# A bound on the index of the row gathers in a masked graph layer pair

### What does this kernel compute?

```python
def _layernorm(x, axis=-1, eps=1e-05): ...
def _L0(input, A, h0, y):                     # first layer
    adj = A * (y @ y.T)                       # only neighbours of the same class count
    row_l1 = jnp.maximum(jnp.sum(jnp.abs(adj), axis=1, keepdims=True), 1e-12)
    return 0.9 * ((adj / row_l1) @ input) + 0.1 * h0
def _L1(x, adj, weight, bias):                # second layer
    support = jnp.concatenate([x, adj @ x], axis=1)
    return jax.nn.relu(support @ weight + bias)

h = jnp.maximum(_layernorm(x), 0.0)
x = x + _L0(h, adj, h0, y)
h = jnp.maximum(_layernorm(x), 0.0)
x = x + _L1(h, adj, weight, bias)
```

### What was edited?

Gathers that fill a slot for the second time or later get a bound on their index. An index above the bound moves nothing, and the slot keeps what it held there. The bound is the last adjacency half row (or the last node row), so it excludes both the index N of unfilled places and the label rows, which are already in the slot. What the first three (four for node rows) groups gather is as before. A factor `filled`, 1 for a listed place and 0 for an unfilled one, is multiplied into the second layer norm's gain, so that stale rows give zero.

```diff
+        filled = sb("filled", [P, LISTED])
...
@@ finish_list
+                    nc.vector.tensor_scalar(filled[0:G, at:at + n], listed[0:G, at:at + n], float(N), None, ALU.is_lt)
...
@@ invert_tile
                     link(nc.vector.reciprocal(gain[0:G, 0:1], spread[0:G, 0:1]))
+                    link(nc.vector.tensor_tensor(gain[0:G, 0:1], gain[0:G, 0:1], filled[0:G, g:g + 1], ALU.mult))
...
+                def skipping(again, last_row):
+
+                    return {"bounds_check": last_row, "oob_is_err": False} if again else {}
...
@@ gather_raw
                     nc.gpsimd.indirect_dma_start(raw[:, g % SLOTS, h * HALF:(h + 1) * HALF], None, half_rows,
-                                                 bass.IndirectOffsetOnAxis(half_index[:, h, g:g + 1], 0)
-                                                 ).then_inc(raw_in[g % SLOTS][h], 16)
+                                                 bass.IndirectOffsetOnAxis(half_index[:, h, g:g + 1], 0),
+                                                 **skipping(g >= SLOTS, HALVES * N - 1)).then_inc(raw_in[g % SLOTS][h], 16)
...
@@ gather_node
                     nc.gpsimd.indirect_dma_start(node[0:G, g % NODE_SLOTS, G:NODE], None, node_rows,
-                                                 bass.IndirectOffsetOnAxis(index[0:G, g:g + 1], 0)
-                                                 ).then_inc(node_in[g % NODE_SLOTS], 16)
+                                                 bass.IndirectOffsetOnAxis(index[0:G, g:g + 1], 0),
+                                                 **skipping(g >= NODE_SLOTS, N - 1)).then_inc(node_in[g % NODE_SLOTS], 16)
```

### What does the profiler show before the change?

The page is one execution under the profiler, slowest core; times in us unless marked ns, Lnnn a source line. Parts: engine busy times, 40 slices in busy tenths (PEclk is TensorE's granted clock), DMA queues, the critical chain, the costliest instruction groups (busy, mean ns, idle before and its releaser), DMA issues.

```text
span 263.8 us, 5609 instructions; the slowest of 8 cores (255.8 to 263.8 us)
## 1 busy us (share of the span) xinstructions
PE 200.8 (76%) x2076; PEld 159.9 (61%) x2076; DVE 192.9 (73%) x502; ACT 162.5 (62%) x311; POOL 143.7 (54%) x153
## 2 busy tenths in 40 slices
PE   1954492978996789997679689876988888889830
PEld 0310272756895677785568578765876766768530
DVE  3079999797467999789377678898498858516891
ACT  2062856856903958597479479876877857858200
POOL 7000539689881487579476477767567747110100
PEclk9985589599979999999799799999799979979955
DMA  6999999969999977899999999999999999600010
GB/s 171 265 315 324 304 331 317 338 209 288 218 279 308 318 323 245 240 259 265 341 314 308 310 315 285 316 328 302 313 344 312 306 347 301 179 3 2 0 50 6
DMA packets 8768, 67.92 MB, mean 257 GB/s; under 512 B 1089, under 2 KB 1346, under 8 KB 3330
## 3 DMA queue, kind: packets, MB, share of 16 engines
q0 software_dynamic: 6256, 50.35, 61.7%
q1 hardware_dynamic: 2482, 17.18, 20.6%
HBM read 67.20 MB, written 0.33 MB: 256 GB/s over the span
## 4 chain that ended last, share of the span: by engine, by line
PE 28%; DMA 25%; DVE 22%; POOL 13%; issue 9%; SPq 1%; POOLq 0%; ACT 0%; DVEq 0%; ACTq 0%
DMA x_all<-node_rows,index 16%; PE psum L452 10%; DMA ring<-at_own 8%; PE psum L362 7%; DVE junk L762 6%; POOL raw L969 5%; PE psum L436 4%; DVE masked_own L688 4%; POOL x_all L978 3%; PE psum L351 3%; POOL x L989 3%; DVE stats L665 2%; PE psum L460 2%; DVE row_hot L717 2%; POOL second L997 1%
## 5 line engine op out<-in xcount | busy, mean ns | idle before, releaser
L452 PE MATMUL psum<-first,masked 125*128 125x257 f16 x680 | 110.0, 286 | 3.7 <-ACT masked L572 3.7
L572 ACT ACTIVATE masked<-psum,minus_one 125x448 fp8e4<-125x448 f32 x170 | 100.2, 634 | 19.6 <-PE psum L436 18.6
L762 DVE SCALAR_TENSOR_TENSOR junk<-raw 112x1250 fp8e4<-112x1250 f32 x68 | 101.2, 1504 | 3.8 <-ACT junk L549 3.8
L452 PEld LDWEIGHTS psum<-first,masked 125*128 125x128 fp8e4 x680 | 61.7, 103 | 10.7 <-ACT masked L572 4.2
L436 PE MATMUL psum<-moving,raw 128*128 128x112 bf16 (+1 forms) x680 | 64.2, 219 | 2.1 <-ACT ring L622 1.7
L436 PEld LDWEIGHTS psum<-moving,raw 128*128 128x128 bf16 (+1 forms) x680 | 53.9, 105 | 9.9 <-ACT ring L622 2.3
L969 POOL DMA_INDIRECT raw<-adj_rows,half_index x34 | 41.7, 1227 | 18.9 <-issue 14.2
L978 POOL DMA_INDIRECT x_all<-node_rows,index x17 | 28.3, 1662 | 12.5 <-PE psum L436 10.6
L362 PE MATMUL psum<-first,masked_own 125*128 125x128 f16 (+1 forms) x400 | 31.8, 238 | 3.5 <-POOL first L946 3.0
L351 PE MATMUL psum<-raw 96*128 96x512 bf16 (+1 forms) x80 | 21.1, 354 | 15.9 <-DVE masked_own L688 15.9
L362 PEld LDWEIGHTS psum<-first,masked_own 125*128 125x128 fp8e4 x400 | 28.0, 108 | 7.8 <-issue 5.4
(11 more groups left out here) (129 smaller groups left out, 215.4 us busy)
## 6 DMA issues: line engine op xcount, KB each, us to landing
ring<-at_own SPq DMA_DIRECT2D x5, 1562.5 KB, 23.3
raw<-at_own SPq DMA_DIRECT2D x2, 1562.5 KB, 37.8
x_all<-x_nodes SPq DMA_DIRECT2D x4, 640.0 KB, 27.4
at_keep<-at_own SPq DMA_DIRECT2D x1, 1562.5 KB, 11.5
raw<-y_t SPq DMA_DIRECT2D x1, 625.0 KB, 5.7
raw<-adj_rows,half_index POOLq DMA_INDIRECT x34
x<-h_own SPq DMA_DIRECT2D x1, 320.0 KB, 37.8
ring<-y_nodes SPq DMA_DIRECT2D x1, 320.0 KB, 11.9
```

Source lines behind the costliest of these rows:

```text
L452: last = nc.tensor.matmul(sum_ps[g % 2][:, 0:SUM], masked[0:ROWS, n % MASKED, b * G:b * G + P], first[0:ROWS, j, :], start=j == 0, stop=j ...
L572: nc.scalar.activation(masked[0:ROWS, n % MASKED, 0:GROUP], bank_of("group", n)[0:ROWS, 0:GROUP], ACT.Relu, bias=minus_one[0:ROWS], satura ...
L762: nc.vector.scalar_tensor_tensor(out=junk[0:G, k % 2 * PART:(k % 2 + 1) * PART], in0=entries, scalar=1.0, in1=entries, op0=ALU.is_equal, o ...
```

### How long did it take before?

| | before |
|---|---|
| time, median of 3 runs | 264.85 us (263.48 to 264.95) |
| the profiled execution's own time | 265.54 us |
| its span on the slowest core | 263.8 us |
| spans of the 8 cores | 255.8 to 263.8 us |
| PE / DVE / ACT / POOL busy | 200.8 / 192.9 / 162.5 / 143.7 us |
| moved by DMA | 67.92 MB, mean 257 GB/s |
| granted TensorE clock, by core | 0.881 to 0.907 |

### What did the forecast say?

The prediction took the gathers to bound the kernel from about 120 to 232 us. From 265 us it took 13 us for twelve periods and 3 us for the last wait, and added 1 us for the multiply: 250 us, range 241 to 262.

### Faster or slower?

Faster: a run takes 3.1% less time than it did.

| | before | changed |
|---|---|---|
| time, median of 4 runs | 264.17 us | 258.02 us (256.25 to 260.04) |
| ratio to before | 1 | 0.9694, 95% interval 0.963 to 0.9758 |
| later session, 7 and 5 runs | 262.74 us | 255.95 us, ratio 0.9735 (0.9715 to 0.9755) |
| the profiled execution's own time | 265.54 us | 256.25 us |
| its span on the slowest core | 263.8 us | 254.5 us |

The change makes the kernel 2.7 to 3.1% faster. That is the forecast direction and about half of the forecast size (250 us, 5.7%). The medians count every run, the ratios only those in which no die ran late, so 258.02 over 264.17 is not the ratio shown.

The account below looks back on a forecast made before the run.

Parts of the forecast that it names:

- The bound: From about 120 to 232 us the gathers bind the kernel: DMA share 0.98 to 1.01, node gathers landing after 10.9 and 10.5 us.
- 16 of 128 rows are 1.0 us a group: Skipping 16 of 128 adjacency rows in 14 groups takes 0.32 MB from each, worth 1.0 us each.
- Twelve periods of 1.1 us: Twelve group periods, each falling from 9.4 to about 8.3 us, give 13 us.
- its strongest way to the other side: Bounded gathers cost GpSimd more, or skipped rows lie on few engines; POOL binds at 10.5 us a period, 275 us; slower 0.10.
- a costlier gather on GpSimd: In the slower case, 1.5 us more per issue, three issues a group, makes POOL the bound at about 10.5 us a period.
- The engines' own floor of 8.3 us a group: ACT's masks, DVE's checks and PE's about 8 us a group let the period fall only from 9.4 to about 8.3 us.
- Group 4's freed bytes: Group 4, partly filled at the end of the first part, loses about 70 rows: 1.6 MB, 5 us of DMA time.
- The wait for the last group's rows: The last wait for gathered rows, 10.5 us, shrinks by some 3 us more.
- The 31 us behind it: The kernel's stretch of 31 us behind 232 us stays as it was.
- The bytes: Of the 50.35 MB that all gathers carry about 8.5 MB go, 27 us of DMA time, not all reaching the end.
- The added multiply: The added multiply costs about 0.1 us a group on DVE, 1 us in the sum.

### Why was the prediction right in its direction and about twice too large?

**The main cause of the outcome.** Before the change the gathers bound the kernel from about 120 us on, at a DMA share of 1.00, and the change took bytes from them. The time fell by only some 3% (ratio 0.9694, in a later session 0.9735) and not by the forecast 5.7% (265 to 250 us), mostly because the label rows that nearly every group now skips, partitions 112 to 127, lie on four of the 16 DMA engines. The other twelve keep their full load, and a group is complete when the last of them is. With label rows gathered again and 16 rows skipped that are spread over all engines, the period between groups was 8.52 us in place of 9.13 us and the time 251.38 us in place of 255.95 us, on the same chip. So the place of the rows accounts for 4.6 us of the 7 to 8 us that were missing.

**The bound: right.** The prediction read it from a full DMA share and from node gathers that took 10.5 to 10.9 us to land. With a bound of 0, so that the gathers move nothing from the fourth group on, the kernel took 237.91 us in its one run and 7.60 us a group, where it had taken 9.55 us.

**16 of 128 rows are 1.0 us a group: the step that failed.** The prediction divided the bytes of the 16 label rows by the mean rate and took all of it off the period, the time from one group to the next, as long as the other engines could follow ("the period can fall only from 9.4 to about 8.3 us"). Measured: from 9.55 to 9.15 us with the whole change, 9.18 us with only the label rows skipped. Twelve periods of 1.1 us were to give 13 us; the step over group 4 and ten periods gave 5.4 us. Why any gain was left when twelve engines have as many packets as before is not shown. A lead: while only about 12 packets were in flight a 10,000-byte packet took about 410 ns, with 16 or more 504 ns (changed kernel, 8 cores, 140 to 200 us). By an estimate from these, 12 packets at a time carry some 290 GB/s and 16 some 317 GB/s, as if the engines shared a limit and those still at work went faster when others are idle. But the mean over all such packets was 486 ns both before and after, and no run tested this alone.

The prediction had the imbalance in hand: its strongest way to the other side said that skipped rows may "lie on a few of the 16 engines and relieve none of the others". It joined this to a costlier gather on GpSimd and priced the two at 275 us. The imbalance came true and cost 0.6 us a group; the costlier gather did not, as an issue took 1,287 ns in place of 1,227 ns. The imbalance should have been priced alone: a loss of the whole microsecond in twelve periods gives 262 us, and the 0.6 us measured afterwards gives 257 us. The Trainium skill, "DMA: Bandwidth & Descriptors", section "The descriptor swizzle", assigns partitions 112 to 127 of a 128-partition transfer to engines 12 to 15; in the traces of the kernels that skip them the count of packets in flight is exactly 12 in 10 to 13% of the time and lower in 2 to 3%, which agrees with it.

**The engines' own floor of 8.3 us a group: too high.** It was added up from busy times of ScalarE, VectorE and TensorE. With no data to wait for it is 7.60 us. This did not matter, because the bytes alone stop at 8.4 us.

**Group 4's freed bytes, 5 us of DMA time of which 1.1 us were to reach the end: right.** Group 4 is the last of the list's first part and only partly filled. The DMA share from 100 to 120 us fell from 0.85 to 0.66 on core 4, and the step from group 4 to 5 gave 1.4 us. With three slots in use the rest became idle DMA.

**The wait for the last group's rows, 3 us less: nearly right.** The step from group 15 to 16 went from 9.53 to 7.35 us, 2.2 us. The 31 us behind it stayed, 30.3 and 29.8 us.

**The bytes: somewhat high for the core that counts.** 8.5 MB were forecast from densities; the slowest core of the changed kernel saved 7.33 MB, the others 8.2 to 10.1 MB. The inputs have 509 and 1,274 listed nodes there, so 42 of 112 places of group 16 are filled, the most of any core, where six others have 0 to 11 and one has 16.

**The added multiply, 1 us: not settled.** The multiply that zeroes unfilled places takes 163 ns 17 times on VectorE, 2.8 us in all, while VectorE waited 8.9 us for TensorE from 140 to 200 us. No run priced it alone.

### What carries over to other kernels?

Rows that a gather skips are worth their bytes only if they lie evenly on the DMA engines: ask of the engine with the most rows left, not of the sum of bytes. A sign to look for after such a change is a DMA share that falls below 1.00 while the engines still wait for data. A mask or a pad that one wants to skip should not sit in 16 neighbouring partitions, and to cut a gather to fewer partitions is no way out before it is timed. Bytes that are saved where all slots are full turn into idle DMA, not into time.

### What had not been expected of the hardware

- Gathers that name 112 partitions in place of 128, with the bytes of the changed kernel, took 656 ns for a 10,000-byte packet in place of 485 ns, with all 16 engines busy, and made the kernel 7.9% slower than before the change (ratio 1.0788). The cause is open: no run isolated it. The node gathers of 112 rows of 3,588 bytes had this form all along.
- A skipped row is not free of a packet: it stays as one of 4 bytes, mostly 7 to 12 ns, and two neighbouring skipped node rows as one of 8 bytes. With a bound of 0, so that nothing moved from the fourth group on, 4,608 packets of 4 bytes were recorded, 816 of which (16 for each gather) the kernel before has too, and the DMA share was 0.03.
- In the changed kernel a 10,000-byte packet took about 410 ns with about 12 packets in flight, and 504 ns with 16 or more; in the later session about 415 and 485 ns.
